# Attention over an adjacency mask with layer norm: new order of the first units (masks, sums of squares, projections, loads)

### What does this kernel compute?

```python
def gnn(x, A_shape, W, bias, b):
    y = jnp.linalg.norm(x, axis=-1, keepdims=True)
    A = x @ x.T / (y @ y.T)
    A = A * b
    A = jnp.tanh(A / 8.0) * 8.0
    A = jnp.exp(A) * A_shape
    A = A / jnp.sum(A, axis=-1, keepdims=True)
    x = A @ x
    return x @ W.T + bias

x = layernorm(x + gnn(x, adj, W, bias, b))
```

### What was edited?

In unit 0 VectorE does both masks and the largest weight before the sums of squares of block 3, and the sums of block 4 go from VectorE to ScalarE, after the exponentials of unit 1. GpSimd scales block 2 ahead of its sums of squares. On TensorE, the transpose of block 2 moves into the middle of unit 1's cosines, the projection of block 1 goes from unit 0 to unit 1 behind whole_D of unit 0, and that of block 2 from unit 1 to unit 2, into the bank accX, ahead of unit 1's transposes; ScalarE copies its value in unit 2. SyncE issues both tiles of unit 1 ahead of x blocks 7 and 4 and the transposed x (xt) of block 1; the load of xt block 3 now stands in the loop, where it waits for the projection of block 1. The waits follow.

```diff
--- before.py
+++ after.py
@@ -329,19 +329,18 @@
             sp.dma_start(bcol[:, :], b.rearrange("(o n) -> o n", o=1).to_broadcast([P, 1])).then_inc(s_b, 16)
             load_D(units[0])
             load_x(5)
-            load_xt(1)
             load_x(3)
             load_x(6)
-            load_x(4)
-            load_x(7)
             load_X(units[1])
             load_D(units[1])
+            load_x(7)
+            load_x(4)
+            load_xt(1)
             load_xt(2)
             load_D(units[2])
-            load_xt(3)
             sp.dma_start(biasb[:, :], bias.rearrange("(o n) -> o n", o=1).to_broadcast([P, D])).then_inc(s_bias, 16)
             for g in range(UNITS):
-                if g + 3 in PREP and PREP[g + 3] > 3:
+                if g + 3 in PREP and PREP[g + 3] > 2:
                     load_xt(PREP[g + 3])
                 load_X(unit(g + 3))
                 load_D(unit(g + 3))
@@ -444,10 +443,9 @@
                     if t.queued and h == 1:
                         low_queued(t, 1)
 
+            scaled(FIRST)
             for J in range(LATER, NB):
                 sums_of_squares(J)
-                if J == LATER:
-                    scaled(FIRST)
             for g in range(UNITS):
                 if g in SCALED and SCALED[g] > FIRST:
                     scaled(SCALED[g])
@@ -483,7 +481,7 @@
 
             def sums_of_squares(J):
                 act.wait_ge(s_x[J], 16)
-                for m in range(C * J, C * J + (C if J == 1 else 2)):
+                for m in range(C * J, C * J + (2 if J in (0, 2) else C)):
                     done = nc.scalar.activation(junk[:, m % C, :], xrow[:, m, :], ACT.Square,
                                                 accum_out=ssq[:, m:m + 1])
                 done.then_inc(s_ssqA, 1)
@@ -603,6 +601,8 @@
                     if t.queued and h == 1:
                         high_queued(t, 1)
                         high_D(t)
+                    if g == 2 and h == 0:
+                        value(2, accX[:, :])
                     if g in PREP and g > 1 and h == 0:
                         J = PREP[g]
                         operand(J, TZ[:, 0, :])
@@ -612,9 +612,9 @@
                 if g == 0:
                     value(0, TZ[:, 0, :])
                 if g == 1:
+                    sums_of_squares(4)
                     value(1, TZ[:, 1, :])
                     operand(2, TZ[:, 0, :])
-                    value(2, TZ[:, 1, :])
                 if g == 2:
                     for J in range(3):
                         value_high(J, v[J][:, :, 0:F])
@@ -720,7 +720,8 @@
             def rest_of_norms():
                 rest = slice(C * ROOTS, NC)
                 i32 = mybir.dt.int32
-                dve.wait_ge(s_ssqV, C * (LATER - ROOTS))
+                dve.wait_ge(s_ssqV, C)
+                dve.wait_ge(s_ssqA, 4)
                 dve.wait_ge(s_sqP, 4 * (NB - LATER))
                 nc.vector.tensor_reduce(ssq[:, C * LATER:NC], squaresP[:, :, 0:D // 8], axis=AX.X, op=ALU.add) \
                     .then_inc(s_ssqP, 1)
@@ -904,10 +905,9 @@
                         operand(PREP[g], TZ[:, 0, :])
                         value_low(PREP[g], by_chunk(TZ[:, 1, :]))
                     if g == 0 and h == 0:
-                        sums_of_squares(3)
+                        largest_weight()
                 if g == 0:
-                    largest_weight()
-                    sums_of_squares(4)
+                    sums_of_squares(3)
                 if g == 1:
                     operand(2, TZ[:, 0, :])
                     add_D(units[0])
@@ -986,6 +986,9 @@
                 p1 = unit(t.g - 1)
                 pe.wait_ge(s_lo, t.a + 1)
                 for c in range(C):
+                    if t.g == 1 and c == 2:
+                        pe.wait_ge(s_v, 1)
+                        transpose_x(2, TZ[:, 0, :])
                     if c % 2 == 0 and p1 is not None:
                         pe.wait_ge(s_mD, 2 * p1.g + c // 2 + 1)
                         if p1.pair:
@@ -1005,7 +1008,7 @@
                 if k < 2 and t.g in PREP:
                     pe.wait_ge(s_lo, PREP[t.g] + 1)
                     if t.g == 1:
-                        pe.wait_ge(s_v, 3)
+                        pe.wait_ge(s_v, 2)
                     else:
                         pe.wait_ge(s_vL, PREP[t.g] + 1)
                     if PREP[t.g] == LASTBLOCK:
@@ -1081,6 +1084,7 @@
                 done.then_inc(s_aggX, 1)
 
             def sum_of_norms():
+                pe.wait_ge(s_v, 3)
                 pe.wait_ge(s_gmax, 2)
                 pe.wait_ge(s_lo, 2)
                 nc.tensor.matmul(accX[:, 0:1], ones[:, :], gmax[:, :], start=True, stop=True) \
@@ -1133,11 +1137,14 @@
                 if g == 0:
                     pe.wait_ge(s_wc, 3)
                     project(0, TZ[:, 0, :])
-                    project(1, TZ[:, 1, :])
                     sums_of_weights()
                 if g == 1:
                     whole_D(p1)
-                if g in PREP:
+                if g == 1:
+                    project(1, TZ[:, 1, :])
+                if g == 2:
+                    project(2, accX[:, :])
+                if g in PREP and g > 1:
                     J = PREP[g]
                     pe.wait_ge(s_lo, J)
                     pe.wait_ge(s_v, min(J, 3))
```

### What did one profiled run look like?

How to read it: one execution, slowest core, us unless ns; L and a number is a source line. 1 busy time by engine, 2 the same in 40 slices (tenths; PEclk the granted TensorE clock), 3 DMA queues, 4 the chain that set the end, 5 groups by cost and what they waited for, 6 DMA issues and landing times.

```text
span 328.8 us, 4800 instructions
## 1 busy us (share of the span) xinstructions
PE 315.9 (96%) x1626; PEld 169.4 (52%) x1626; DVE 248.9 (76%) x391; ACT 256.2 (78%) x428; POOL 277.6 (84%) x200
## 2 busy tenths in 40 slices
PE   6979999999999999999999999989999999999994
PEld 5535545555555445545555455444545455464564
DVE  4799986679647876479769378696677778888786
ACT  6757969667876978687869669787968769787695
POOL 2371189989999999999999999999999978979845
PEclk9999999999999999999999999999999999999999
DMA  6999973799379559999569998699999999655007
GB/s 182 394 415 416 402 285 66 187 419 383 67 196 422 150 107 400 238 400 360 171 127 410 211 376 320 157 324 305 288 331 286 365 287 358 152 196 106 3 3 254
DMA packets 63480, 86.43 MB, mean 263 GB/s; under 512 B 51552, under 2 KB 52320, under 8 KB 55264
## 3 DMA queue, kind: packets, MB, share of 16 engines
q1 hardware_dynamic: 63312, 86.06, 80.0%
q10 hardware_dynamic: 144, 0.07, 0.1%
HBM read 71.43 MB, written 2.10 MB: 224 GB/s over the span
## 4 chain that ended last, share of the span: by engine, by line
PE 50%; POOL 23%; DVE 9%; ACT 6%; issue 5%; DMA 4%; SPq 2%; POOLq 0%; DVEq 0%; ACTq 0%
PE S L994 14%; POOL DL L442 12%; PE accX L1070 5%; PE accX L1069 5%; PE accD L1051 5%; POOL DH L435 5%; PE accD L1043 5%; PE TZ L1016 5%; PE accD L1045 5%; PE accX L1080 4%; DMA M<-in_adj 4%; DVE M L805 4%; POOL XSL L425 4%; ACT S L538 2%; ACT S L540 2%
## 5 line engine op out<-in xcount | busy, mean ns | idle before, releaser
L442 POOL TENSOR_TENSOR DL<-M,DH 128x1024 f16<-128x1024 f32 x64 | 135.9, 2133 | 3.2
L538 ACT ACTIVATE S<-S,scale 128x1024 f32<-128x1024 f32 x72 | 78.5, 1090 | 51.1 <-PE S L994 48.9
L796 DVE SCALAR_TENSOR_TENSOR M<-S,M 128x1024 f32<-128x1024 f32 x56 | 68.3, 1219 | 47.2 <-ACT S L540 47.0
L805 DVE SCALAR_TENSOR_TENSOR M<-S,M 128x1024 f32<-128x1024 f32 x72 | 87.6, 1216 | 12.2 <-ACT S L540 12.1
L540 ACT ACTIVATE S<-S 128x1024 f32<-128x1024 f32 x72 | 72.6, 1008 | 2.3
L435 POOL CAST DH<-M 128x1024 f16<-128x1024 f32 x52 | 54.0, 1038 | 13.2 <-DVE M L805 13.0
L994 PE MATMUL S<-xhi 128*128 128x512 f16 x140 | 53.2, 380 | 3.0 <-DVE M L805 2.9
L425 POOL TENSOR_TENSOR XSL<-M,XSH 128x1024 f16<-128x1024 f32 x24 | 51.3, 2139 | 3.4 <-ACT XSH L555 3.3
L994 PE MATMUL S<-xlo,xhi 128*128 128x512 f16 x140 | 53.1, 379 | 0.0
L994 PE MATMUL S<-xhi,xlo 128*128 128x512 f16 x140 | 53.1, 379 | 0.0
L1043 PE MATMUL accD<-DH,vH 128*128 128x512 f16 x128 | 48.6, 379 | 1.9 <-POOL DH L435 1.9
(11 more groups left out here) (137 smaller groups left out, 357.9 us busy)
## 6 DMA issues: line engine op xcount, KB each, us to landing
M<-in_adj SPq DMA_DIRECT2D x64, 1024.0 KB, 8.6
xrow<-in_x SPq DMA_DIRECT2D x8, 256.0 KB, 9.2
xT<-in_xt SPq DMA_DIRECT2D x8, 256.0 KB, 9.3
out<-xrow SPq DMA_DIRECT2D x7, 256.0 KB, 2.1
XH<-XSH SPq DMA_TRANSPOSE x12, 5.2
XL<-XSL SPq DMA_TRANSPOSE x12, 4.3
out<-xrow SPq DMA_DIRECT2D x3, 64.0 KB, 1.9
wrow<-in_wt SPq DMA_DIRECT2D x1, 64.0 KB, 3.7
```

The source lines that it names most:

```text
L442: nc.gpsimd.tensor_tensor(DL[t.d % 2][:, part, :], M[slot(t.tileD)][:, part, :], DH[t.d % 2][:, part, :], ALU.subtract).then_inc(s_LD, 1)
L538: nc.scalar.activation(half, half, ACT.Tanh, scale=scale[:, :]).then_inc(s_tanh, 1)
L796: nc.vector.scalar_tensor_tensor(tile, S[:, part, :], PSCALE, tile, ALU.mult, ALU.mult) \
L805: nc.vector.scalar_tensor_tensor(tile, S[:, part, :], PSCALE, tile, ALU.mult, ALU.mult) \
```

### How long did it take before?

| | before |
|---|---|
| median of 3 runs | 329.14 us (329.08 to 329.64) |
| the profiled execution's own time | 330.48 us |
| span of the profile | 328.8 us |
| PE busy | 315.9 us (96%) |
| POOL busy | 277.6 us (84%) |
| ACT busy | 256.2 us (78%) |
| DVE busy | 248.9 us (76%) |
| HBM read | 71.43 MB |

### Did it help?

The edit hardly moved the run time (-0.4%).

| | before | after |
|---|---|---|
| median | 329.12 us of 8 runs (328.68 to 329.64) | 327.88 us of 8 runs (327.40 to 328.16) |
| ratio | 1 | 0.996, 95% interval 0.9949 to 0.9971 |
| the profiled execution's own time, its span | 330.48 us, 328.8 us | 327.97 us, 326.2 us |

The change makes the kernel 1.24 us (0.4%) faster.

The account below looks back on a forecast made before the run. The first 35 us, one chain through DMA, VectorE and TensorE, was taken to bound the change's effect: 1.9 us gained less 1.0 given back leaves 0.9, so 329.1 - 0.9 = 328.2 us, 8 times in 10 between 327.3 and 329.6.

Parts of the forecast that it names:

- the shift lasted to the end: Behind the first 35 us PE is busy 96% of the span, so a shift of the start should last to the end.
- The landing of tile D: Unit 1's tile D: three transfers, 0.79 MB, go behind it; at 415 GB/s its mask can start 1.9 us earlier.
- The 1.8 to 1.9 us that the mask ahead of the sums was to save: Unit 0: mask before block 3's sums ends TensorE's 1.90 us wait; cosines and whole_D come 1.8 to 1.9 us earlier.
- the wait and the tile hold the start back alike: TensorE's wait for unit 0's second mask and unit 1's tile D: both paths into unit 2 move by about 1.9 us.
- The 1.0 us given back for the projections: Block 2's projection (about 1.06 us) and value copy in unit 2, block 1's projection in unit 1: 1.0 us lost.
- The rival, a dry DMA queue: Late block 1 xt or x block 4 stalls TensorE, SyncE; DMA dry some 2 us; 330.1 us; slower overall 0.16.

### Why the sum held although one of its steps failed

**The main cause.** The kernel became 1.24 us faster (329.12 to 327.88 us) because the adjacency tiles of unit 1 now land earlier, while VectorE no longer does block 4's sums of squares ahead of unit 1's masks (its multiplications by these tiles). There are two traces of the kernel before, of executions of 330.48 and 329.57 us. In them the mask of unit 1's tile D began at 22.44 and 21.48 us, both times when the tile had landed (in the first, VectorE too was busy until then, with the mask of the other tile, X); after the change it began at 19.50 us and waited for no DMA. In the second trace VectorE has no idle time from that mask until unit 3's cosines begin, 10.60 us later; that stretch takes 10.61 us with only unit 0's masks moved ahead of block 3's sums, and 10.59 us with x blocks 7 and 4 alone loaded later. So in these three traces tile D's mask sets when unit 3's cosines begin.

With the loads alone put back, the mask waited 1.28 us for its tile again and the gain was gone (ratio 0.9994, interval 0.9974 to 1.0015, against 0.9949 to 0.9971 for the change). The sums have to leave VectorE with it: with only x blocks 7 and 4 loaded later, VectorE waited 4.09 us for block 4 and the kernel took 332.12 us. Loads and sums together, with everything else as before, took 328.00 us, but with an interval of 0.9945 to 1.0011: that they are enough by themselves is likely and not settled. GpSimd's new order was not tested by itself.

**Where it went.** Against the second trace of before, unit 1's cosines begin 0.31 us sooner. From there to unit 2's cosines it takes 0.95 us less (8.30 to 7.35): TensorE no longer waits for unit 0's second mask. From there to unit 3's cosines it takes 0.07 us more, although block 2's projection (0.89 us) now lies there; so 0.82 us of waiting for VectorE went from that stretch. Together: 0.31 + 0.95 - 0.07 = 1.19 us. By an estimate from these traces VectorE could now let unit 3's cosines begin at 19.50 + 10.60 = 30.10 us. They begin at 30.89 us, for TensorE, which waits for nothing from 14.70 us on, has no sooner done its work; so about 0.8 of the 1.98 us by which tile D's mask moved is not used. Behind the start of unit 3's cosines every kernel took 295.3 to 295.7 us, so the shift lasted to the end, as forecast.

**The landing of tile D, 1.9 us earlier by the bytes moved behind it:** right, as far as the traces tell. Its mask began 2.0 to 2.9 us earlier than in the two traces of before, and in neither of them could it have begun sooner. The landing after the change is bounded only by that, since nothing waited for it.

**The 1.8 to 1.9 us that the mask ahead of the sums was to save:** wrong, and this is the step that failed. The 1.90 us wait was that of one execution, in which TensorE did unit 0's first cosines at half rate; the second trace of before has 0.77 us, and 0.95 us went from that stretch. Nor does this wait carry the result. With the masks moved alone the kernel took 329.13 us (no gain that shows). The kernel after with block 3's sums back between the masks kept the gain (328.15 us, ratio 0.9974), although its trace still has a wait of 0.77 us for that mask; with only the loads and block 4's sums changed the wait was 1.85 us, and the median 328.00 us. In both of these unit 1's cosines had begun 1.0 us sooner than after the change (13.62 and 13.69 us, against 14.70), and in the second of them block 2's projection does not lie between unit 2's and unit 3's cosines, so TensorE had time for the wait. That the wait and the tile hold the start back alike, as the first trace suggests, did not hold either: in the second trace the tile came last.

**The 1.0 us given back for the projections:** about right for the work (block 2's projection is 0.89 us of TensorE's time, in a stretch where it waits for nothing), but the measured time shows no such price. With the projections put back, and block 1's value ahead of block 4's sums on ScalarE, the kernel took 328.19 us (ratio 0.9963), no faster than the whole change. Its only trace, of an execution 1.3 us below that median, has unit 3's cosines 1.15 us sooner than after the change, so whether the place costs something in some executions stays open. Without the second edit it took 329.23 us: block 1's value then stood behind sums that waited for the late x block 4, and TensorE idled 0.94 us. The projections had to move, or the value had to.

**The rival, a dry DMA queue:** it came and cost nothing that shows. Between 20 and 23 us DMA moved 186 GB/s (416 before), since SyncE waits for block 1's projection before unit 3's tiles; the first mask of unit 3 waited 0.39 us for ScalarE, and for no tile.

The forecast of 328.2 us thus lay 0.3 us from the measured time in part by luck. It was 1.9 less 1.0 us. The traces have 0.95 us in place of the 1.9, and 0.89 in place of the 1.0; the rest came from two terms that the forecast did not have, the 0.82 us in which TensorE waited for VectorE in unit 2 and the 0.31 us ahead of unit 1's cosines: 0.95 + 0.82 + 0.31 - 0.89 = 1.19 us.

### What carries over to other kernels?

Order loads by which wait they end: a transfer that nobody needs soon belongs behind the tile that the busiest chain waits for, but move its consumers first, for an engine that works in program order turns a late operand into a wait of everything behind it (here 1.2 us gained, or 2.9 us lost). Before pricing a start-up wait from one trace, compare the profiled execution's own time with the median: 1.4 us apart here, more than the whole effect. And an experiment that puts one part back can make a wait of its own; read its trace before its time.

### What did the runs show of the hardware?

In the first trace of before, the 512-column matmuls of unit 0's first cosines stood 0.43 us apart from 8.2 to 11.6 us, and so they did with the projections put back; in the second trace of before and in that of after it was 0.22 us. In columns per ns that is 512 / 430 = 1.2 and 512 / 215 = 2.4, the figures of the lower and of the higher of TensorE's two levels (1.2 and 2.4 GHz), while the granted clock of the stretch reads 1.00 in all four. TensorE had been idle for 0.69 us ahead of them in each, so why two executions ran at the lower rate stays open. The Trainium skill, TensorE: Matmul & The Clock Gate, describes a gate on the clock with these two levels in its part 1; the two spacings agree with that.

A VectorE operation on two 128x128 operands took 0.29 us in one trace and 1.18 us in another (the weights' absolute values, in the second trace of before and in after); in the latter it ran while GpSimd did a TENSOR_TENSOR of 1.04 us. Masks, which read one operand from PSUM, took 1.21 to 1.23 us beside the same GpSimd work. The Trainium skill, Trainium Architecture — The Big Picture, section "What this means for kernel authors", says that VectorE and GpSimd share a port pair under an exclusive lock; the 1.18 us agrees with that.
